# Where tokens are sorted to their experts: scattered inside the attention loop, or gathered behind it

## The chip, the cores and the metric

The kernel runs on one core of one Trainium2 chip. Its five engines work side by side, each through a list of instructions of its own: TensorE (PE) multiplies matrices, VectorE (DVE), ScalarE (ACT) and GpSimd (POOL) work on tiles of 128 partitions, and SyncE (SP) issues transfers. POOL issues indirect transfers too, which take or put each row of a tile at an address from a list. Engines wait for each other by semaphores. The metric is the device time of one execution in microseconds (us).

## The reference

A block of a transformer on 8 batches of 512 tokens with 128 features: linear attention, then softmax attention with 16 heads of 8, then a mixture of 8 experts of which each token takes the one with the highest gate logit. Cut to what matters here:

```python
x = x + ga * linear_attention(layernorm(x) * (1 + ca) + sa)
h = layernorm(x) * (1 + cb) + sb

y = h + softmax_attention(layernorm(h) * ln1_w + ln1_b) @ w_proj
z = layernorm(y) * ln2_w + ln2_b
logits = z @ gate_w + gate_b                         # 4096 tokens, 8 experts
one_hot = onehot(argmax(logits))
hid = gelu(einsum('td,edh->teh', z, w1))             # 128 -> 512
out = einsum('te,ted->td', one_hot, einsum('teh,ehd->ted', hid, w2))
result = x + gb * (y + out)
```

## The kernel before

The 4096 tokens are 32 tiles of 128 (T = 32, P = 128, D = 128). A first stage, to about 260 us, is the linear attention. The softmax attention is a loop over n = 0 to 31, each n a group of four heads of one batch. In n DVE takes 16 maxima over 512 scores (`maximum`, L1290) for the n two later, PE makes the scores twice (`max_scores` L853, `scores` L874), ACT the exponentials (L1495), PE the products with the values (L885). In n also one tile of tokens, f = n − 4, is finished: DVE divides (`d_normalise`, L1295 and L1297), PE turns it back (`d_turn_back`, L904), projects it, DVE adds it to the tokens (`add`, L1303). POOL then makes that tile's rows (`rows_of`, the sums of the norm through L611 and its scaling at L642, and `row_rest`, L617 to L620), one n later. A row of a token is 384 numbers: the normed token, the factor gb, and the rest of the sum. `d_turn_back` also turns the normed tile f − 2 for its gate logits (`gated`, L396), and so waits for POOL. SP stores each tile's rows to the DRAM tensor token_rows, in the tokens' order (`store`, L423 to L430), from four row buffers.

The last two n have no maxima. Behind the loop, the drain finishes the last four tiles together: DVE statistics (ve4 at L1401), POOL the shift (nm4 at L701, nb4 at L705), ACT the rows, PE the logits, DVE their last addition (L1404).

Then `route`: DVE compares logits, PE counts the tokens ahead of each by fp32 products and, with 32 products of 128 x 128 matrices, turns the places into a list of tokens in the experts' order (L1747 to L1812). Each expert's tokens fill tiles of their own, so there are MT = 39 tiles. POOL gathers their rows (L1862), 14 tiles ahead and then one after each scatter of a result to the output (L1867):

```python
for j in range(FIRST_GATHERS):
    gather(j)
...
for j in range(MT):
    scatter(j)
    if j + FIRST_GATHERS < MT:
        gather(j + FIRST_GATHERS)
```

For each tile PE turns it (L1900), DVE scales it (L1735), PE makes the up products from weights that ACT copied (L1907, L1831), ACT the gelu (L1836), PE the down products (L1916), DVE the multiplication and addition (L1741, L1744). The order on each engine is the order in which the code is written; nothing reorders it. Each engine's part of `attention` and of `route` stands in a block, and a block ends for all engines together.

## Time and profile before

| what | us |
|---|---|
| median of three runs | 787.52 (785.67, 787.52, 787.70) |
| the profiled execution, its own time | 785.37 |
| its span from the first to the last instruction | 783.5 |
| PE busy | 652.4 (83%) |
| DVE busy | 604.0 (77%) |
| ACT busy | 493.2 (63%) |
| POOL busy | 435.6 (56%) |

The shares are means over stages with different limits, so a stage's own windows tell more than they do. The first expert tile is turned at 651.92 us, and the last product ends at 772.58. "PEclk" in a window is the part of TensorE's full clock that was granted. "Idle before" is the time that an engine stood before an instruction, with what ended it; a releaser "remote" is one that the trace couldn't find among the core's own work, "issue" is time in which nothing seen was waited for.

### The profile page before, as it was taken

To read this page: it belongs to the slowest core of one execution; us is meant where nothing else is said; L and a number is where in the kernel's file an instruction comes from. 1 tells how busy PE (TensorE), PEld (TensorE's weight loads), DVE (VectorE), ACT (ScalarE), POOL (GpSimd) and SP (SyncE) were. 2 spreads that over 40 slices of the span, in tenths; PEclk is the share of its full clock that TensorE was granted. 3 is DMA by queue.
4 is the path that set the end of the run, shared out by engine and by line. 5 is a ranking of instruction groups with operands and counts; after the bars stand their busy time and mean duration, and the time that the engine had idled before them with its cause. 6 is when DMAs were issued, how large, how long until landed. Compare 5 with 4: busy or idle time off the path is not lost. (4 is left out here: it accounts for less than half of the span.)

```text
span 783.5 us, 16271 instructions
## 1 busy us (share of the span) xinstructions
PE 652.4 (83%) x5448; PEld 341.3 (44%) x5448; DVE 604.0 (77%) x1441; ACT 493.2 (63%) x1005; POOL 435.6 (56%) x963
## 2 busy tenths in 40 slices
PE   4598888998877988999999999999999534667694
PEld 2366656665553122233333233333322324667693
DVE  6788999989779987999999999999991271323242
ACT  3444576666553578888888888888888202424251
POOL 3213656655664463366666676767676617565653
PEclk9699999999998699999999999999999756889898
DMA  6664224423632111363021120303000004232310
GB/s 177 176 208 123 70 66 150 138 74 114 196 90 81 41 42 41 96 213 101 21 72 53 38 86 12 102 22 102 23 22 21 34 26 124 72 89 69 88 54 11
DMA packets 40738, 65.41 MB, mean 83 GB/s; under 512 B 7949, under 2 KB 33648, under 8 KB 37457
## 3 DMA queue, kind: packets, MB, share of 16 engines
q1 hardware_dynamic: 36432, 53.75, 22.2%
q0 software_dynamic: 3744, 9.77, 4.4%
q10 hardware_dynamic: 480, 0.85, 0.5%
q8 instruction: 45, 0.74, 0.4%
q14 instruction: 37, 0.30, 0.1%
HBM read 43.20 MB, written 21.45 MB: 83 GB/s over the span
## 5 line engine op out<-in xcount | busy, mean ns | idle before, releaser
L1495 ACT ACTIVATE arena<-pair 128x512 f32<-128x512 f32 x512 | 281.3, 603 | 48.5 <-PE pair L874 46.5
L1290 DVE TENSOR_REDUCE arena<-bank 128x1 f32<-128x512 f32 x388 | 250.7, 684 | 7.2 <-PE bank L853 6.0
L874 PE MATMUL pair<-q_stack,k_stack 64*128 64x512 bf16 x512 | 161.9, 388 | 7.2 <-ACT arena L1495 6.9
L853 PE MATMUL bank<-k_stack,q_stack 63*128 63x512 bf16 x388 | 137.8, 398 | 8.7 <-DVE arena L1290 5.0
L885 PE MATMUL bank<-arena,values 128*9 128x512 f32 x1024 | 134.8, 599 | 0.2 <-ACT arena L1495 0.2
L611 POOL TENSOR_TENSOR arena<-arena 128x1 f32<-128x1 f32 (+6 forms) x364 | 79.7, 219 | 28.5
L1123 DVE TENSOR_TENSOR arena<-bank,cst 128x512 f32<-128x512 f32 x128 | 82.2, 684 | 15.4 <-PE bank L723 14.8
L1290 DVE TENSOR_REDUCE arena<-pair 128x1 f32<-128x512 f32 x124 | 84.5, 682 | 1.9 <-PE pair L853 1.5
L853 PEld LDWEIGHTS bank<-k_stack,q_stack 63*128 63x128 bf16 x388 | 33.3, 93 | 106.9 <-ACT arena L1500 26.0
L1836 ACT ACTIVATE fq_all<-bank 128x512 f32<-128x512 f32 x39 | 23.2, 594 | 74.3 <-remote 46.0
L874 PEld LDWEIGHTS pair<-q_stack,k_stack 64*128 64x128 bf16 x512 | 42.1, 93 | 59.6 <-ACT arena L1495 37.9
L1735 DVE TENSOR_SCALAR arena<-pair,lnw 128x128 f32<-128x128 f32 x39 | 15.9, 408 | 43.6 <-PE pair L1900 21.4
L853 PE MATMUL pair<-k_stack,q_stack 63*128 63x512 bf16 x124 | 49.0, 395 | 0.5 <-ACT v_all L1517 0.3
L1867 POOL DMA_INDIRECT out_dram<-arena,e_token_u x32 | 32.3, 1008 | 30.8 <-DVE arena L1744 22.4
L1411 ACT ACTIVATE arena<-bank,den_eps 128x512 f32<-128x512 f32 x32 | 21.7, 677 | 42.2 <-PE bank L749 42.1
L1907 PE MATMUL bank<-arena,h_all 128*128 128x128 f32 x312 | 48.0, 305 | 0.0
L1916 PE MATMUL pair<-arena,fq_all 128*128 x208 | 32.5, 306 | 18.4 <-ACT fq_all L1836 15.0
L1907 PEld LDWEIGHTS bank<-arena,h_all 128*128 128x128 f32 x312 | 44.9, 221 | 0.0
L738 PE MATMUL bank<-fq_all,arena 128*128 128x128 f32 x192 | 31.9, 290 | 14.1 <-ACT arena L1411 13.4
L545 POOL TENSOR_SCALAR arena<-arena 128x4 f32<-128x4 f32 x24 | 5.5, 228 | 66.9 <-DVE arena L1159 66.7
L749 PE MATMUL bank<-arena,values 128*9 128x128 f32 x1024 | 41.3, 280 | 0.0
L1916 PEld LDWEIGHTS pair<-arena,fq_all 128*128 128x128 f32 x208 | 29.1, 216 | 20.7 <-issue 20.6
(269 smaller groups left out, 1268.6 us busy)
## 6 DMA issues: line engine op xcount, KB each, us to landing
linear_parts<-arena SPq DMA_DIRECT2D x8, 768.0 KB, 3.7
q_stack<-linear_parts SPq DMA_DIRECT2D x48, 128.0 KB, 3.0
softmax_parts<-arena SPq DMA_DIRECT2D x8, 768.0 KB, 4.0
q_stack<-softmax_parts SPq DMA_DIRECT2D x48, 128.0 KB, 2.9
k_stack<-softmax_parts SPq DMA_DIRECT2D x48, 128.0 KB, 2.9
token_rows<-arena SPq DMA_DIRECT2D x32, 192.0 KB, 1.9
k_stack<-linear_parts SPq DMA_DIRECT2D x42, 128.0 KB, 2.9
arena<-in_L_ffn_w_dram SPq DMA_DIRECT2D x16, 256.0 KB, 4.5
```

What stands on the lines that cost most here:

```text
L611: done(pool.tensor_tensor(half[:, 0:w], src[:, 0:w], src[:, w:2 * w], ALU.add))
L738: pe.matmul(b_nm[:, cols], spad[u][:, c - 1, cols], k.fq_all[:, b * L + c * P:b * L + (c + 1) * P], start=(gg == 0), stop=False, skip_grou ...
L749: last = pe.matmul(b_nm[VW * j:VW * j + E + 1, cols], vp[u][:, c, GH * (2 * hp + gg) + j, :], b_am[:, g % 2, gg, j, :], start=(c == 0), st ...
L853: pe.matmul(bank[:], qs[b % 2][rows, slot, qt * P:(qt + 1) * P], ks[b % 2][rows, slot, :], start=True, stop=True).then_inc(d_s_m, 1)
L874: pe.matmul(b_s[s % len(b_s)][:], ks[u][rows, 2 * g + x, kt * P:(kt + 1) * P], qs[u][rows, 2 * g + x, :], start=True, stop=True).then_inc( ...
L885: last = pe.matmul(b_num[VW * q:VW * q + E + 1, :], vp[b % 2][:, kt, GH * g + q, :], pt[:, kt % 2, q % 2, q // 2, :], start=(kt == 0), sto ...
L1123: dve.tensor_tensor(b_am[:, g % 2, gg], k.tiles(b_at[gg][:], GH), k.rep(k.causal, GH), ALU.mult).then_inc(s_am, 1)
L1290: dve.reduce_max(mx[:, m % 2, col:col + 1], bank[:], AX).then_inc(d_s_mr, 1)
L1495: act.activation(pt[:, kt % 2, x, half, :], b_s[s % len(b_s)][:], ACT.Exp, scale=SCALE).then_inc(d_s_e, 1)
L1867: pool.indirect_dma_start(out_rows, rows_at(token_u, j), yo[j], None, bounds_check=T * P - 1, oob_is_err=False).then_inc(s_sc, 16)
L1907: last = pe.matmul(b_up[j % R3][:, c * P:(c + 1) * P], w1c[j % R4][:, c * P:(c + 1) * P], xt[j % R4], start=True, stop=True)
L1916: last = pe.matmul(b_dn[j % R3][:, 0:D], hid[j % R4][:, c * P:(c + 1) * P], k.w2_all[:, bass.ds(e * HID + c * D, D)], start=(c == 0), stop ...
```

## The change

The DRAM tensor of rows gets eight regions of (T + 1) x 128 rows, one for each expert, and a row one number more, the token's own number. A tile's rows are scattered to their places in the regions as soon as a batch of four tiles has its logits. For this DVE takes seven small operations per batch (`choose`), at n = 10, 14, 18, 22 and 26 one behind each of the first seven maxima, and at n = 30 all seven in a row. PE adds the tokens ahead of each with two fp32 products (`summed`) inside `d_turn_back`, and ACT copies 32 columns more. POOL makes the row numbers (`places`) and scatters (`scatter`), from n = 11 on a tile per n. There are ten row buffers. SP's stores are gone; one store of 8 x 128 padding rows at n = 0 takes their place.

On DVE at n = 10 the order before (h_all holds the tokens, arena and pair or bank the maxima and their scores):

```order
L1303 TENSOR_TENSOR h_all<-h_all,pair 128x136
L1290 TENSOR_REDUCE arena<-bank 128x1 x3
L1290 TENSOR_REDUCE arena<-pair 128x1
L1290 TENSOR_REDUCE arena<-bank 128x1 x2
L1290 TENSOR_REDUCE arena<-pair 128x1
L1290 TENSOR_REDUCE arena<-bank 128x1
```

And now, with L1406 the maxima and L1436 to L1453 the choices of a batch:

```order
L1419 TENSOR_TENSOR h_all<-h_all,pair 128x136
L1406 TENSOR_REDUCE arena<-bank 128x1
L1436 TENSOR_REDUCE d_top<-h_all 128x4
L1406 TENSOR_REDUCE arena<-bank 128x1
L1438 TENSOR_TENSOR d_equal<-h_all,d_top 128x32
L1406 TENSOR_REDUCE arena<-bank 128x1
L1440 TENSOR_TENSOR d_equal<-d_equal,cst 128x32
L1406 TENSOR_REDUCE arena<-pair 128x1
L1442 TENSOR_REDUCE d_top<-d_equal 128x4
L1406 TENSOR_REDUCE arena<-bank 128x1
L1445 TENSOR_TENSOR d_onehot<-d_equal,d_top 128x4x8
```

So the maxima of the n two later stand behind one small operation each.

The drain: the maximum over experts of the last tiles goes in two parts (tiles 24 to 27 with the logits of 26 and 27 made apart, then 28 to 31); `d_turn_back` of tiles 28 and 29 no longer turns the normed tiles 26 and 27, and so doesn't wait for them. The rest of the last four rows moves from POOL to DVE (`end_rows`). In the last two n PE makes four scores ahead, over five banks in place of three. On POOL before, from the end of tile 26's rows to the start of tile 27's:

```order
L642 TENSOR_SCALAR arena<-arena 128x128
L617 TENSOR_TENSOR arena<-h_all,gb_all 128x128
L618 COPY arena<-gb_all 128x128
L620 TENSOR_TENSOR arena<-x_all,arena 128x128
L611 TENSOR_TENSOR arena<-h_all 128x64
```

And now the same place, with L650 the end of tile 26's rows, L657 to L664 the row numbers of tiles 20 to 23, and L674 four scatters:

```order
L650 TENSOR_TENSOR arena<-x_all,arena 128x128
L657 TENSOR_TENSOR d_products<-arena,d_onehot 128x32
L661 TENSOR_TENSOR d_products<-d_products 128x4x4
L661 TENSOR_TENSOR d_products<-d_products 128x4x2
L661 TENSOR_TENSOR d_products<-d_products 128x4
L664 CAST d_places_u<-d_products 128x4
L674 DMA token_rows<-arena,d_places_u 33792x385 x4
L640 TENSOR_TENSOR arena<-h_all 128x64
```

Tile 27's first operation (L640) moved behind ten others.

In place of the routing chain stands a table of 23 small DVE operations (`table`): which tile belongs to which expert, and at which row it begins. Where an expert's last tile isn't full, it begins earlier and takes rows again that the tile before had; `drop` sends their results outside the output. In the experts' stage POOL before:

```order
L1862 DMA v_all<-token_rows,e_fetch_u 128x384 x10
L1862 DMA x_all<-token_rows,e_fetch_u 128x384 x4
L1867 DMA out_dram<-arena,e_token_u 4096x128
L1862 DMA x_all<-token_rows,e_fetch_u 128x384
L1867 DMA out_dram<-arena,e_token_u 4096x128
```

And now the beginning of SP's part, which reads a row number into a register (L1944) and loads 128 rows in one piece (L1947), 20 tiles ahead:

```order
L1944 TENSOR_LOAD e_offset_i
L1944 ISA x2
L1947 ISA
L1947 DMA v_all<-token_rows 128x385
L1944 TENSOR_LOAD e_offset_i
L1944 ISA x2
L1947 ISA
L1947 DMA v_all<-token_rows 128x385
```

The loads went from POOL to SP, and POOL keeps the 39 scatters of results (L2003), one after another.

The diff, cut to its core:

```diff
...
+SLOTS = 10
+ROW = 3 * D + 1
+REGION = (T + 1) * P
...
-        k.rows_dram = nc.dram_tensor("token_rows", [T * P, 3 * D], F32).ap()
+        k.rows_dram = nc.dram_tensor("token_rows", [NE * REGION, ROW], F32).ap()
...
+        def row_slot(f):
+
+
+            i = (f + 6) % SLOTS
+            return rows_low[:, i] if i < C else rows_high[:, i - C]
+
+        def dispatched(f):
+
+
+            return (f - 6) // C if f >= 6 and f % C == 2 and f < END else -1
+
         def gated(f):
 
-            return LAG <= f < END + LAG
+            return LAG <= f < END
...
-                    if n >= G + LAG:
-                        store(n - G - LAG)
-                for f in range(END - LAG, T):
-                    store(f)
+                    if n == 0:
+                        sp.wait_ge(d_s_pf, 1)
+                        sp.dma_start(k.rows_dram.rearrange("(e r) w -> e r w", e=NE)[:, 0:P, :].rearrange("e r w -> r e w"),
+                                     rows_low[:, 0].unsqueeze(1).to_broadcast([P, NE, ROW])).then_inc(d_s_pd, 16)
...
+                    done(pool.tensor_copy(row[:, 3 * D:ROW], k.ids[:, f:f + 1]))
...
+                def places(b):
+
+                    pool.wait_ge(d_s_fe, C * b + 7)
+                    chosen = k.e_oh[:, :, 1:C + 1].rearrange("p e t -> p t e")
+                    done(pool.tensor_tensor(k.e_prod[:], k.tiles(d_ot[:, 2, 2 * D:2 * D + C * NE], C), chosen, ALU.mult))
+                    after()
+                    w = NE // 2
+                    while w:
+                        done(pool.tensor_tensor(k.e_prod[:, :, 0:w], k.e_prod[:, :, 0:w], k.e_prod[:, :, w:2 * w], ALU.add))
+                        after()
+                        w //= 2
+                    pool.tensor_copy(k.pos_u[:, C * b:C * b + C], k.e_prod[:, :, 0]).then_inc(d_s_po, 1)
+
+                def scatter(f):
+                    pool.wait_ge(d_s_po, f // C + 1)
+                    if f < END:
+                        pool.wait_ge(d_s_xy, f + 1)
+                        pool.wait_ge(d_s_xn, f + 1)
+                    else:
+                        pool.wait_ge(d_s_xe, 4)
+                        pool.wait_ge(d_s_xl, f - END + 1)
+                    pool.indirect_dma_start(k.rows_dram, bass.IndirectOffsetOnAxis(ap=k.pos_u[:, f:f + 1], axis=0),
+                                            row_slot(f), None, bounds_check=NE * REGION - 1, oob_is_err=False
+                                            ).then_inc(k.s_rs[(f + 6) % SLOTS], 16)
...
+                    if n >= 11:
+                        f = n - 11
+                        if f % C == 0:
+                            places(f // C)
+                        scatter(f)
+                for f in range(NB - 11, END - C):
+                    scatter(f)
                 rows_of(END - 1)
...
-                for f in range(END, T):
-                    pool.wait_ge(d_s_xy, f)
-                    pool.wait_ge(k.s_rs[f % C], 16 * (f // C))
-                    row_rest(f)
+                for f in range(END - C, T):
+                    scatter(f)
...
+                def summed(b, out):
+
+                    pe.wait_ge(d_s_cu, b + 1)
+                    pe.matmul(out, k.cst[:, C_BEFORE:C_BEFORE + P], k.e_oh[:, :, 1:C + 1].rearrange("p e t -> p t e"),
+                              start=True, stop=False)
+                    return pe.matmul(out, k.cst[:, C_ONES:C_ONES + P], k.e_cum[:, :, 0:C].rearrange("p e t -> p t e"),
+                                     start=False, stop=True)
...
+                    if dispatched(f) >= 0:
+                        last = summed(dispatched(f), bank[:, 2 * P:2 * P + C * NE])
...
+                def choose(b, i):
+
+                    lg, first = h[:, C * b + LAG:C * b + C + LAG, D:HS], k.cst[:, C_FIRST:C_FIRST + NE]
+                    dve.wait_ge(d_s_dv, choice[0])
+                    if i == 0:
+                        if b == 0:
+                            dve.wait_ge(d_s_di, 1)
+                        if b < B - 2:
+                            dve.wait_ge(d_s_fh, C * b + C + LAG)
+                        chosen(dve.reduce_max(k.e_mx[:], lg, AX))
+                    elif i == 1:
+                        chosen(dve.tensor_tensor(k.e_eq[:], lg, k.e_mx[:].unsqueeze(2).to_broadcast([P, C, NE]), ALU.is_equal))
+                    elif i == 2:
+                        chosen(dve.tensor_tensor(k.e_eq[:], k.e_eq[:], k.rep(first, C), ALU.mult))
+                    elif i == 3:
+                        chosen(dve.reduce_max(k.e_mx[:], k.e_eq[:], AX))
+                    elif i == 4:
+                        wait(dve, d_s_po, b)
+                        chosen(dve.tensor_tensor(k.e_oh[:, :, 1:C + 1].rearrange("p e t -> p t e"), k.e_eq[:],
+                                                 k.e_mx[:].unsqueeze(2).to_broadcast([P, C, NE]), ALU.is_equal))
+                    elif i == 5:
+                        dve.tensor_tensor_scan(k.e_cum[:].rearrange("p e t -> p (e t)"), k.e_mask[:].rearrange("p e t -> p (e t)"),
+                                               k.e_oh[:].rearrange("p e t -> p (e t)"), 0.0, ALU.mult, ALU.add
+                                               ).then_inc(d_s_cu, 1)
+                    elif i == 6:
+                        dve.wait_ge(d_s_cu, b + 1)
+                        chosen(dve.tensor_copy(k.e_oh[:, :, 0], k.e_cum[:, :, C]))
...
+                def placed(b):
+                    dve.wait_ge(d_s_px, b - B + 3)
+                    tokens = k.e_oh[:, :, 1:C + 1].rearrange("p e t -> p t e")
+                    chosen(dve.tensor_tensor(k.e_eq[:], k.tiles(b_num[:, 0:C * NE], C), tokens, ALU.mult))
+                    dve.wait_ge(d_s_dv, choice[0])
+                    chosen(dve.reduce_sum(k.e_pos[:], k.e_eq[:], AX))
+                    dve.wait_ge(d_s_dv, choice[0])
+                    dve.tensor_copy(k.pos_u[:, C * b:C * b + C], k.e_pos[:]).then_inc(d_s_po, 1)
...
+                    total = b_num[:, C * NE:C * NE + NE]
+                    done(dve.tensor_tensor(count[:], total, k.region[:], ALU.subtract))
+                    done(dve.tensor_scalar(limit[:], total, -float(P), None, ALU.add))
+                    after()
+                    done(dve.tensor_tensor(over[:], count[:].unsqueeze(2).to_broadcast([P, NE, T]), k.rep(starts[:, 0:T], NE),
+                                           ALU.is_gt))
+                    after()
+                    done(dve.reduce_sum(used[:], over[:], AX))
+                    after()
+                    done(dve.tensor_tensor_scan(end[:], k.cst[:, C_ONES:C_ONES + NE], used[:], 0.0, ALU.mult, ALU.add))
...
+                    done(dve.tensor_scalar(k.drop[:], expert[:], k.cst[:, C_ROW:C_ROW + 1], float(T * P), ALU.is_gt, ALU.mult))
...
+                                if n >= 10 and n % C == 2 and 4 * kt + j < 7:
+                                    choose((n - 10) // C, 4 * kt + j)
+                        elif n == NB - 2 and kt == 0:
+                            for i in range(7):
+                                choose((n - 10) // C, i)
...
+                end_logits(LAST, LAG, 1)
+                for i in range(7):
+                    choose(B - 2, i)
+                end_rows()
+                placed(B - 2)
+                end_logits(END, C, 2)
+                for i in range(7):
+                    choose(B - 1, i)
+                placed(B - 1)
+                table()
 
...
+                for f in range(LAST, END):
+                    pe.wait_ge(d_s_xn, f + 1)
+                    last = pe.transpose(b_s[2][:, (f - LAST) * P:(f - LAST + 1) * P], row_slot(f)[:, 0:D], k.ident)
+                last.then_inc(d_s_xt, 1)
+                pe.wait_ge(d_s_xc, 1)
+                for f in range(LAST, END):
+                    last = pe.matmul(b_s[1][:, (f - LAST) * NE:(f - LAST + 1) * NE], d_ot[:, f - LAST, D:2 * D], gatew[:],
+                                     start=True, stop=True)
+                last.then_inc(d_s_lp, 1)
+                summed(B - 2, b_num[:, 0:C * NE]).then_inc(d_s_px, 1)
                 for f in range(END, T):
                     c = f % C
                     pe.wait_ge(d_s_xl, f - END + 1)
-                    last = pe.transpose(b_s[0][:, c * P:(c + 1) * P], rows_out[:, c, 0:D], k.ident)
+                    last = pe.transpose(b_s[0][:, c * P:(c + 1) * P], row_slot(f)[:, 0:D], k.ident)
                 last.then_inc(d_s_xt, 1)
-                pe.wait_ge(d_s_xc, 1)
-                for c in range(C):
-                    last = pe.matmul(b_s[1][:, c * NE:(c + 1) * NE], d_ot[:, c, D:2 * D], gatew[:], start=True, stop=True)
+                pe.wait_ge(d_s_xc, 2)
+                for f in range(END, T):
...
+            @block.sync
+            def _(sp):
+                for i in range(SLOTS):
+                    sp.wait_ge(k.s_rs[i], 16 * len(range((i - 6) % SLOTS, T, SLOTS)))
+                for j in range(MT):
+                    first = sp.value_load(k.offset_i[0:1, j:j + 1], min_val=0, max_val=NE * REGION - P)
+                    wait(sp, s_yo, j - XIN + 1)
+                    wait(sp, s_tk, j - XIN + 1)
+                    sp.dma_start(xin[j % XIN], k.rows_dram[bass.ds(first, P), :]).then_inc(s_tr[j % XIN], 16)
...
+                    dve.tensor_tensor(token_u[:, j:j + 1], xin[j % XIN][:, 3 * D:ROW], k.drop[:, j:j + 1], ALU.add
+                                      ).then_inc(s_tk, 1)
...
-                def gather(j):
-                    wait(pool, s_yo, j - XIN + 1)
-                    pool.indirect_dma_start(xin[j % XIN], None, k.rows_dram, rows_at(fetch_u, j),
-                                            bounds_check=T * P - 1, oob_is_err=False).then_inc(s_tr[j % XIN], 16)
 
                 def scatter(j):
                     pool.wait_ge(s_yo, j + 1)
-                    pool.indirect_dma_start(out_rows, rows_at(token_u, j), yo[j], None,
-                                            bounds_check=T * P - 1, oob_is_err=False).then_inc(s_sc, 16)
-
-                for i in range(C):
-                    pool.wait_ge(k.s_rs[i], 16 * (T // C))
-                pool.wait_ge(s_fu, 1)
-                for j in range(FIRST_GATHERS):
-                    gather(j)
-                pool.wait_ge(s_tu, 1)
+                    pool.wait_ge(s_tk, j + 1)
+                    pool.indirect_dma_start(out_rows, bass.IndirectOffsetOnAxis(ap=token_u[:, j:j + 1], axis=0), yo[j],
+                                            None, bounds_check=T * P - 1, oob_is_err=False).then_inc(s_sc, 16)
+
                 for j in range(MT):
                     scatter(j)
-                    if j + FIRST_GATHERS < MT:
-                        gather(j + FIRST_GATHERS)
                 pool.wait_ge(s_sc, 16 * MT)
...
```

## Rows read from the trace of the kernel before

**Rows 1.** Windows: us; busy PE, PEld, DVE, ACT, POOL; PEclk; DMA share; GB/s

```profile
300.00:588.00 288.00, 282.26 (x2032) 87.16 (x2031) 283.91 (x512) 253.66 (x518) 185.35 (x607) 1.00 0.22 68
...
647.10:745.20 98.10, 64.99 (x452) 61.80 (x453) 24.18 (x77) 34.17 (x56) 63.15 (x62) 0.81 0.31 89
...
751.00:770.00 19.00, 18.25 (x164) 18.02 (x163) 7.99 (x26) 10.03 (x17) 10.58 (x11) 1.00 0.16 47
```

**Rows 2.** ACT's grouped waits (us, times, longest), 640 to 750, then 750 to 784

```profile
ACT fq_all L1836 <- remote: 46.0, 11, 10.1
...
ACT fq_all L1836 <- PE bank L1907: 10.5, 9, 2.5
```

**Rows 3.** Timeline of one expert tile: start us, us, instruction [idle before <-releaser]

```profile
684.95 1.06 PE L1907 MATMUL bank<-arena,h_all 128*128 128x128 f32 x8
...
689.29 1.03 POOL L1862 DMA_INDIRECT v_all<-token_rows,e_fetch_u  x1 [0.30 <-issue]
...
691.36 0.60 ACT L1836 ACTIVATE fq_all<-bank 128x512 f32<-128x512 f32 x1 [5.90 <-remote]
```

**Rows 4.** Timeline, first and last product of the experts' stage on PE

```profile
651.92 0.45 PE L1900 MATMUL pair<-cst,v_all 128*128 128x128 f32 x1 [6.22 <-DMA v_all<-token_rows,e_fetch_u]
...
771.43 1.15 PE L1916 MATMUL pair<-arena,fq_all 128*128 x8 [0.60 <-ACT fq_all L1836]
```

**Rows 5.** Timeline of PE, up products of three tiles

```profile
693.97 1.92 PE L1907 MATMUL bank<-arena,h_all 128*128 128x128 f32 x8
...
749.01 1.06 PE L1907 MATMUL bank<-arena,h_all 128*128 128x128 f32 x8
...
768.87 1.06 PE L1907 MATMUL bank<-arena,h_all 128*128 128x128 f32 x8
```

**Rows 6.** Timeline of DVE from the last logits through the routing

```profile
628.11 0.19 DVE L1404 TENSOR_TENSOR h_all<-h_all,pair 128x32 f32<-128x32 f32 x1 [6.47 <-PE pair L1114]
629.19 0.42 DVE L1747 TENSOR_REDUCE f_mx<-h_all 128x32 f32<-128x256 f32 x1 [0.89 <-PEq L412]
...
644.86 0.48 DVE L1796 TENSOR_TENSOR f_past<-cst,f_ends 128x312 f32<-128x312 f32 x1
...
646.87 0.18 DVE L1811 CAST e_fetch_u<-f_fetch 128x39 uint32<-128x39 f32 x1
646.97 0.18 DVE L1812 CAST e_token_u<-f_token 128x39 uint32<-128x39 f32 x1
```

**Rows 7.** Timeline of DVE in the softmax loop

```profile
572.41 0.69 DVE L1290 TENSOR_REDUCE arena<-bank 128x1 f32<-128x512 f32 x1
573.02 0.25 DVE L1295 RECIPROCAL arena<-bank 128x16 f32<-128x16 f32 x1
573.30 0.29 DVE L1297 TENSOR_TENSOR arena<-bank,arena 128x128 f32<-128x128 f32 x1
573.51 0.68 DVE L1290 TENSOR_REDUCE arena<-bank 128x1 f32<-128x512 f32 x1
574.11 0.68 DVE L1290 TENSOR_REDUCE arena<-pair 128x1 f32<-128x512 f32 x1
```

**Rows 8.** Timeline of PE and POOL in the drain

```profile
616.58 0.47 PE L904 MATMUL bank<-cst,arena 128*128 128x128 f32 x1 [3.48 <-POOL arena L642]
...
621.72 0.23 POOL L701 TENSOR_SCALAR arena<-arena 128x4 f32<-128x4 f32 x1 [4.01 <-DVE arena L1401]
...
623.10 0.20 POOL L705 TENSOR_TENSOR arena<-arena 128x4 f32<-128x4 f32 x1
```

**Rows 9.** Timeline of SP's queue, and the page's DMA issues (KB each, us to landing)

```profile
239.29 0.59 SPq L209 DMA_DIRECT2D k_stack<-softmax_parts  x1
...
token_rows<-arena SPq DMA_DIRECT2D x32, 192.0 KB, 1.9
```

**Rows 10.** Timeline of POOL, first and last of a tile's row work

```profile
578.74 0.32 POOL L611 TENSOR_TENSOR arena<-h_all 128x64 f32<-128x64 f32 x1 [2.01 <-DVE h_all L1303]
...
586.82 0.45 POOL L620 TENSOR_TENSOR arena<-x_all,arena 128x128 f32<-128x128 f32 x1
```

More of the change, by code:

```diff
@@ L293, in attention @@
         ve4, nm4, rs4, nb4 = d([C]), d([C]), d([C]), d([C])
-        rows_out = k.tiles(k.a_space[:, 5504 - 3 * D * C:], C)
+        rows_low = k.tiles(k.a_space[:, 5504 - ROW * C:], C)
+        rows_high = k.tiles(k.b_space[:, T * D:T * D + ROW * (SLOTS - C)], SLOTS - C)
+        count, limit, used, end, base, shifted = (d([NE]) for i in range(6))
+        over, past, own, begin = d([NE, T]), d([MT, NE]), d([MT, NE]), d([MT, NE])
+        expert, offset = d([MT]), d([MT])
         h = k.h_tiles
@@ L984, in step @@
                     ahead = n + 2 < NB
-                    scores(n, kt, 0)
+                    if not ahead:
+                        for i in range(4):
+                            scores(n, kt, i)
+                    if ahead:
+                        scores(n, kt, 0)
                     if ahead:
@@ L1764, in _ @@
-                done(dve.reduce_sum(used[:], over[:], AX))
-                after()
-                done(dve.tensor_tensor_scan(end[:], k.cst[:, C_ONES:C_ONES + NE], used[:], 0.0, ALU.mult, ALU.add))
-                after()
-                done(dve.tensor_tensor(base[:], end[:], used[:], ALU.subtract))
-                after()
-                done(dve.tensor_scalar(base[:], base[:], float(P), None, ALU.mult))
-                dve.wait_ge(s_pr, 2)
-                done(dve.tensor_tensor(row[:], k.tiles(k.bank[0][:, 0:T * NE], T), sums[:].rearrange("p e t -> p t e"),
-                                       ALU.add))
@@ L1796, in _ @@
-                done(dve.tensor_tensor(past[:], across(INDEX[:, 0:MT], NE), k.rep(end[:], MT), ALU.is_ge))
-                after()
-                done(dve.reduce_sum(expert[:], past[:], AX))
-                after()
-                done(dve.tensor_scalar(expert[:], expert[:], float(NE - 1), None, ALU.min))
-                after()
-                dve.tensor_copy(expert_i[:], expert[:]).then_inc(s_ex, 1)
-                dve.wait_ge(s_tk, 1)
-                done(dve.tensor_scalar(token[:], k.bank[2][:, MT:2 * MT], -float(P), float(T * P), ALU.mult, ALU.add))
```

302 lines of the change are left out of this document (151 added, 151 removed).

## The prediction

> **What bounds the kernel now.** I read the grouped waits first, then windows over the stages, then the timeline of each stage's first and last instruction. Three stages matter. In the softmax attention DVE is busy 283.91 of 288.00 us and PE 282.26 [rows 1]: DVE's maxima (L1290) set the pace, and whatever DVE gets more there is paid. In the experts' stage nobody is full. Between 647 and 745 us PE is busy 64.99 of 98.10 us, DVE 24.18, ACT 34.17, and POOL, which only issues indirect transfers there, 63.15 [rows 1]. The waits say who is late: ACT's gelu (L1836) stands 46.0 us, in 11 waits, with a releaser that the trace can't name ("remote") [rows 2]. One of them in full [rows 3]: PE's eight up products end by the records at 684.95 + 1.06 = 686.0, POOL issues an indirect transfer at 689.29, and ACT begins the gelu at 691.36, after 5.90 us of idle. The result was made and seen five microseconds late. I find this only while POOL alternates gathers (L1862) and scatters (L1867), each 1.03 us with 0.30 before it, so 1.33 us apart [rows 3].
>
> The stage runs from 651.92 to 771.43 + 1.15 = 772.58 [rows 4]: 120.7 us for 39 tiles, 3.09 each. Toward its end the gathers are used up, and from 750 on the gelu waits only for PE's products, with the releaser named, 10.5 us in 9 waits [rows 2]. From the up products at 749.01 to those at 768.87 ten tiles pass in 19.86 us, 1.99 each [rows 5], with scatters still going out; PE is then busy 18.25 of 19.00 us and its clock is granted whole, against 0.81 before [rows 1]. So the gap between 3.09 and 1.99 is what the stage loses. The remaining piece is the routing chain between the last logits (628.11 + 0.19 = 628.30 [rows 6]) and the first transposition at 651.92, which stood 6.22 us for a gathered tile [rows 4]: 23.6 us.
>
> **The change part by part, against the profiled execution's 785.37 us.** The runs' median, 787.52, stands 2.15 above it, and I add that at the end.
>
> Choosing the expert moves into the loop: seven small DVE operations per batch of four tiles, for five batches between maxima, 35 in all; a sixth batch's seven fall where no maxima are left, at nothing. The trace of before shows one pair woven so: a reciprocal and a multiplication between two maxima, which begin 573.51 − 572.41 = 1.10 us apart [rows 7]; two maxima with nothing between lie 574.11 − 573.51 = 0.60 apart, so the pair added 0.50, or 0.25 each. Two small casts of the routing follow 0.10 after one another [rows 6]. These are the ends; I take 0.17, as the new ones have 4 to 40 columns and the pair 16 and 128: **+6.0** (3.5 to 8.8). Each waits for the one before it, which a maximum of 0.69 us covers.
>
> PE sums the choices of a batch with two fp32 products more inside the turning back. One small fp32 product is 0.47 us [rows 8]; five batches make 4.7 us at most, PE has 5.7 us to spare in the stretch [rows 1], and values or scores behind them come later only where no bank is ahead: **+1.0** (0 to 2.5).
>
> SP's 32 stores (1.9 us each until landed [rows 9]) leave the loop. None is waited for, so nothing is won. In their place POOL gets a copy of 0.2 us and a scatter per tile and five small operations per batch. A tile's row work takes 586.82 + 0.45 − 578.74 = 8.53 us and POOL then stands 2.01 us [rows 10], so the period is 10.54. Four periods, with 1.2 us for the seven choices, are 43.4 us; POOL's part is 4 × (8.53 + 0.2 + 1.33) + 1.5 for the places + about 1 for copying values = 42.7. It just fits, and the cover for all scatters is 0.7 us in 43. I cost it at nothing; if it is gone, the second rival prices it. The pad store on SP stands where SP is idle. POOL's new preparations stand ahead of the loop, where POOL waits for DVE's linear attention, and cost nothing either.
>
> The drain is reordered. PE no longer waits 3.48 us at 616.58 for tile 27's rows [rows 8]. But the chain to the last shift goes over POOL: it stood 4.01 us for DVE at 621.72 and finished the shift at 623.10 + 0.20 [rows 8]; now five small operations and four scatters (1.5 + 5.3 us) stand ahead of tile 27's row work. Tile 26's ends two periods after the one shown, 578.74 + 2 × 10.54 + 8.53 = 608.3 [rows 10]; that puts the row work's end near 623.5 and the shift at 625.2, 1.9 late; with what POOL has fallen behind by then I take **+3** (−4.6 if PE's 3.48 and a part of POOL's wait are all won, +8 if POOL is five late). Eight more scatters follow the shift, beside DVE's table.
>
> The routing chain: before, 23.6 us. Now from the logits: seven choices at 0.22 (a 32-column addition was 0.19 [rows 6]) = 1.5; three small products, 3 × 0.47 [rows 8] = 1.4; the places 0.7; the table of 23 operations, 11 over 39 × 8 or 8 × 32 numbers at 0.48, two reductions at 0.42 and ten small ones at 0.18 (all from [rows 6]), with gaps 8.4; a barrier 0.89 [rows 6]; SP's issue 0.59 and the landing 1.9 [rows 9]. SP's loading of a row number into a register isn't in the trace; between nothing and the 1.03 us of an indirect issue [rows 3] I take 0.5. Sum 15.9, so **−7.7** (−10 to −4). The 32 × 32 permutation with its matmuls is gone. The last scatters of rows, from 626 on, eight at 1.33 with a wait for the last places at 634, land at about 641, ahead of the first load at 643.
>
> The experts: POOL has 39 scatters and no gather; SP, idle before, loads each tile directly at about 1.1 us (0.59 + 0.5), with 20 tiles ahead. Hence I expect the pace of 749 to 769 from the start. PE's clock begins low, and an up product of a tile took 1.92 us then, not 1.06 [rows 5]: two tiles at 2 × 1.92 + 0.45 = 4.3 make 8.6. Then 36 × 1.99 = 71.6 to the last up product, and 772.58 − 768.87 = 3.7 behind it: 83.9 against 120.7, **−36.8**. PE's 18.25 of 19.00 leaves 4% at most: −39.7 at best. DVE's one operation more per tile (token numbers, 0.2) has room: 7.99 of 19.00 [rows 1]. What is late next is PE itself.
>
> Sum: 785.37 + 6.0 + 1.0 + 3.0 − 7.7 − 36.8 = 750.9; with 2.15, **753**.
>
> **Rivals.** First, results stay late. What holds PE's results back may be the transfers and not POOL's issuing: the number of transfers, 39 in and 39 out, is the same, each tile in is the same size, and the waits don't say which it is. Against it: the stretch with scatters alone has no such wait to speak of, at 47 GB/s against 89 [rows 1]. Then the stage stays at 120.7 and 785.37 + 6 + 1 + 3 − 7.7 = 787.7, with 2.15 **790**. The Trainium skill, "DMA: Bandwidth & Descriptors", section "Issuing engines are not separate DMA queues", speaks for this one: transfers of all issuers interleave on the same 16 DMA engines, and another issuer saves only issuing time. By that rule alone the sum would be the 790; the trace leaves the DMA engines 69% idle in the stage [rows 1], and so bears out a smaller part of it.
>
> Second, POOL becomes the bound of the attention, and the kernel slower. A scatter cost 1.33 us while DVE was busy a quarter of the time; in the loop DVE is at 98.6% [rows 1], and 24 scatters now stand in POOL's chain ahead of the drain's shift. If each takes x, the end moves by 24 (x − 1.33), less some 4 us of room. The gain of 34.5 is gone at x = 2.9, about as if a scatter were held for 2.3 maxima. Held for three, x = 3.40, it is 24 × 2.07 − 4 = +46: **799**. For it: POOL's margin is 0.7 in 43. Against: POOL's own operations on SBUF run beside these maxima, which read PSUM banks, at 0.32 and 0.45 us [rows 7, 10]. The Trainium skill, "SBUF — State Buffer", section "🔬 SBUF: two separate sides", warns of this: descriptors of transfers issued by POOL aren't written while DVE holds the shared port, 620 ns becoming about 3100. At that 3.10 the estimate would be 24 × 1.77 − 4 = +38, 791; it binds the lock to operations of DVE's faster modes or with two SBUF inputs, which the maxima are not.
>
> Third, half the lateness stays: one indirect transfer per tile still goes out all through, and at 2.5 us per tile the stage gains 18.5 less: **771**.
>
> **How the numbers follow.** The forecast .62, its own range 738 to 768 (pace 1.91 to 2.2, choices 3.5 to 8.8, drain −4.6 to +8). Results late .10; POOL the bound .08; half .17; below 738 .03. The range 736 to 790 leaves out the second rival and the tails. Of this kernel a measurement can tell about 0.3%, 2.4 us, from no change. Faster .82: the forecast, the third and the lower tail. Within 0.3% .06, slower .12: the first rival lies at +2.3 and is split over both, the second is all slower.
>
> **What would show it.** In the changed profile: ACT's remote waits gone from the experts' stage, and 2.0 us per tile nearly from its start with the clock whole; the first transposition 16 us after the last logits; the softmax loop 6 to 7 us longer, DVE still above 98% busy there; the drain's shift about 2 us later than the loop's shift explains, POOL not DVE ahead of it. Wrong would be: gelu waiting as before with POOL at a third of its load (first rival), scatters above 2 us each in the loop with DVE waiting for PE and PE for POOL (second), or SP's register loads pacing the tiles.

## The result, and the profile after

The changed kernel takes 741.79 us (median of 8, 741.15 to 743.90), the kernel before beside it 786.67 (784.55 to 788.81): 0.9435 of it, 95% interval 0.9419 to 0.9452. Forecast were 753 and a range of 736 to 790. In a second job the pair stood at 743.83 and 784.23, ratio 0.948 (0.9467 to 0.9493), so the gain is 40 to 45 us. The profiled execution of the changed kernel took 743.74, its span is 742.0 against 783.5 before, 41.5 less; the ledger below is made on these two spans.

| stretch, by the same instructions in both traces | before | after | change | forecast |
|---|---|---|---|---|
| start to the gate bias on DVE (285.43, 287.12) | 285.4 | 287.1 | +1.7 | 0 |
| to the last addition in the loop (588.92, 593.60) | 303.5 | 306.5 | +3.0 | +7.0 |
| drain, to the end of the last logits (628.30, 640.21) | 39.4 | 46.6 | +7.2 | +3.0 |
| routing, to the first transposition (651.92, 657.48) | 23.6 | 17.3 | −6.3 | −7.7 |
| experts, to the last product (772.58, 734.47) | 120.7 | 77.0 | −43.7 | −36.8 |
| from there to the end | 10.9 | 7.5 | −3.4 | 0 |
| sum | 783.5 | 742.0 | −41.5 | −34.5 |

The first line is the spread between executions: the versions below, with the same code up to there, have 285.5 to 287.8.

The experts' stage, first as a window with the columns of [rows 1] (us; busy PE, PEld, DVE, ACT, POOL; clock; DMA share; GB/s), then ACT's grouped wait for the gelu, which answers to [rows 2], then PE's and POOL's timeline (start, us, instruction):

```profile
656.00:731.00 75.00, 72.85 (x635) 72.59 (x636) 39.48 (x148) 46.69 (x76) 34.01 (x35) 0.96 0.48 132
```

```profile
ACT fq_all L1986 <- PE bank L2022: 23.6, 38, 3.1
```

```profile
657.48 0.45 PE L2015 MATMUL pair<-cst,v_all 128*128 128x128 f32 x1 [14.28 <-DMA v_all<-token_rows]
...
663.33 1.06 PE L2022 MATMUL bank<-arena,h_all 128*128 128x128 f32 x8
...
665.23 1.06 PE L2022 MATMUL bank<-arena,h_all 128*128 128x128 f32 x8
...
731.47 1.06 PE L2022 MATMUL bank<-arena,h_all 128*128 128x128 f32 x8
732.37 2.10 PE L2031 MATMUL pair<-arena,fq_all 128*128 x16
```

```profile
691.49 0.97 POOL L2003 DMA_INDIRECT out_dram<-arena,e_token_u  x1 [0.92 <-issue]
693.38 0.97 POOL L2003 DMA_INDIRECT out_dram<-arena,e_token_u  x1 [0.93 <-issue]
```

The reader is to see that PE is busy 72.85 of 75.00 us, where it was 64.99 of 98.10, that ACT's unnamed 46.0 us are gone, and that the up products come every 1.90 us from the third tile on: (731.47 − 663.33) / 36 = 1.893. POOL now stands 0.93 us between two scatters, where it stood 0.30 [rows 3]. In the drain, the same view for DVE and POOL:

```profile
633.57 0.17 DVE L1648 TENSOR_TENSOR h_all<-h_all,pair 128x16 f32<-128x16 f32 x1 [12.54 <-PE pair L1214]
```

```profile
619.16 1.10 POOL L674 DMA_INDIRECT token_rows<-arena,d_places_u  x1 [0.81 <-POOL d_places_u L664]
620.56 0.99 POOL L674 DMA_INDIRECT token_rows<-arena,d_places_u  x1 [0.31 <-issue]
...
624.12 0.34 POOL L640 TENSOR_TENSOR arena<-h_all 128x64 f32<-128x64 f32 x1
...
634.30 0.20 POOL L783 TENSOR_TENSOR arena<-arena 128x4 f32<-128x4 f32 x1
```

DVE waits 12.54 us for logits that hang on tile 27's rows, and the shift comes at 634.30, not at 623.10 [rows 8]: POOL is the end of that chain.

### The profile page after: what moved, and what is told of

It reads as the page before. It is cut to its first block and busy times, and to the rows that moved or that the text cites. A ratio compares the mean times of both kernels' runs of the same rounds, so it can differ in the third digit from the quotient of the medians.

```text
span 742.0 us, 16686 instructions
## 1 busy us (share of the span) xinstructions
PE 639.4 (86%) x5446; PEld 333.8 (45%) x5446; DVE 611.1 (82%) x1537; ACT 493.5 (67%) x1005; POOL 436.7 (59%) x1006
## 5 line engine op out<-in xcount | busy, mean ns | idle before, releaser
L1752 ACT ACTIVATE arena<-pair 128x512 f32<-128x512 f32 x506 | 278.2, 603 | 50.5 <-PE pair L957 48.1
L1406 DVE TENSOR_REDUCE arena<-bank 128x1 f32<-128x512 f32 x388 | 251.6, 683 | 7.4 <-PE bank L929 6.5
L957 PE MATMUL pair<-q_stack,k_stack 64*128 64x512 bf16 x506 | 158.0, 386 | 5.8 <-ACT arena L1752 4.9
L640 POOL TENSOR_TENSOR arena<-arena 128x1 f32<-128x1 f32 (+6 forms) x364 | 80.3, 221 | 28.5
L1406 DVE TENSOR_REDUCE arena<-pair 128x1 f32<-128x512 f32 x124 | 84.5, 681 | 1.5 <-PE pair L929 1.1
L957 PEld LDWEIGHTS pair<-q_stack,k_stack 64*128 64x128 bf16 x506 | 40.6, 93 | 48.2 <-ACT arena L1752 24.4
L2003 POOL DMA_INDIRECT out_dram<-arena,e_token_u x32 | 31.1, 972 | 43.6 <-DVE arena L1965 25.2
L674 POOL DMA_INDIRECT token_rows<-arena,d_places_u x32 | 34.5, 1079 | 18.6 <-POOL arena L650 5.6
L2022 PE MATMUL bank<-arena,h_all 128*128 128x128 f32 x312 | 42.7, 282 | 0.0
L2022 PEld LDWEIGHTS bank<-arena,h_all 128*128 128x128 f32 x312 | 39.6, 199 | 0.0
L1981 ACT ACTIVATE h_all<-arena 128x512 f32 x39 | 24.6, 630 | 21.2 <-PEq L449 16.4
L814 PEld LDWEIGHTS bank<-fq_all,arena 128*128 128x128 f32 x192 | 27.4, 199 | 23.0 <-ACT arena L1668 17.3
```

The source lines that it names most:

```text
L640: done(pool.tensor_tensor(half[:, 0:w], src[:, 0:w], src[:, w:2 * w], ALU.add))
L674: pool.indirect_dma_start(k.rows_dram, bass.IndirectOffsetOnAxis(ap=k.pos_u[:, f:f + 1], axis=0), row_slot(f), None, bounds_check=NE * REG ...
L814: pe.matmul(b_nm[:, cols], spad[u][:, c - 1, cols], k.fq_all[:, b * L + c * P:b * L + (c + 1) * P], start=(gg == 0), stop=False, skip_grou ...
L957: pe.matmul(score_bank(s)[:], ks[u][rows, 2 * g + x, kt * P:(kt + 1) * P], qs[u][rows, 2 * g + x, :], start=True, stop=True).then_inc(d_s_ ...
L1406: dve.reduce_max(mx[:, m % 2, col:col + 1], bank[:], AX).then_inc(d_s_mr, 1)
L1752: act.activation(pt[:, kt % 2, x, half, :], score_bank(s)[:], ACT.Exp, scale=SCALE).then_inc(d_s_e, 1)
```

## Experiments on the experts' stage

Two theories stood: it is POOL's issuing that makes PE's results late, or it is something in what is moved (the bytes, or rows that lie apart). Four kernels take them to pieces; in each the stage from the first transposition to the last product is to be held against 77.0 us.

**Loads by POOL.** SP's part of `route` is left out, and POOL has:

```diff
+                for j in range(14):
+                    load(j)          # value_load of the row number and pool.dma_start, as SP did
                 for j in range(MT):
                     scatter(j)
+                    if j + 14 < MT:
+                        load(j + 14)
```

> The changed kernel, with the experts' tiles loaded in one piece as before, but issued by POOL in the old pattern (14 ahead, then one after each scatter) and not by SP. Theory: POOL's issuing of a load and a scatter by turns is what made PE's results late; then ACT's unnamed waits come back, the stage from the first transposition to the last product takes 100 to 120 us in place of 77.0, and the time is 765 to 785. Rival (it was the scattered rows that were gathered, not who issues): the rows lie in one piece here too, so the stage stays near 77 and the time at 742 to 746.

Measured: 753.01 us, stage 83.2. Of the 6.2 us most are one wait of ACT, in the one place where scatters had piled up and went out in a row, after the last load. POOL's timeline, and behind it ACT's, whose last column is the idle time with its releaser:

```profile
716.51 0.55 POOL L2001 DMA_DIRECT2D x_all<-token_rows  x1
717.37 1.02 POOL L1994 DMA_INDIRECT out_dram<-arena,e_token_u  x1 [0.30 <-issue]
718.73 0.55 POOL L2001 DMA_DIRECT2D x_all<-token_rows  x1 [0.35 <-DVE arena L1956]
719.60 1.02 POOL L1994 DMA_INDIRECT out_dram<-arena,e_token_u  x1 [0.31 <-DVE e_token_u L1949]
720.92 1.00 POOL L1994 DMA_INDIRECT out_dram<-arena,e_token_u  x1 [0.30 <-DVE arena L1956]
722.23 0.97 POOL L1994 DMA_INDIRECT out_dram<-arena,e_token_u  x1 [0.30 <-issue]
723.51 0.97 POOL L1994 DMA_INDIRECT out_dram<-arena,e_token_u  x1 [0.30 <-issue]
724.79 0.97 POOL L1994 DMA_INDIRECT out_dram<-arena,e_token_u  x1 [0.30 <-issue]
```

```profile
727.46 0.60 ACT L1977 ACTIVATE fq_all<-bank 128x512 f32<-128x512 f32 x1 [5.23 <-remote]
```

So my theory as I had written it falls: POOL may issue a load and a scatter by turns. It may also issue direct loads in a row. At the start of the stage it made 14 of them, 1.15 us apart, and no gelu had an unnamed wait. These are the first and the last of the loads, and the last gelu beside them:

```profile
655.22 0.60 POOL L2001 DMA_DIRECT2D v_all<-token_rows  x1 [5.63 <-issue]
...
670.52 0.54 POOL L2001 DMA_DIRECT2D x_all<-token_rows  x1 [0.61 <-DVE e_token_u L1949]
```

```profile
669.68 0.60 ACT L1977 ACTIVATE fq_all<-bank 128x512 f32<-128x512 f32 x1 [0.62 <-PE bank L2025]
```

The rival, that it takes scattered rows, doesn't hold either: the spare gathers below read rows that lie in one piece. The two kernels before them try the bytes and POOL's work.

**Every load twice, by SP,** the second into spare buffers.

> The changed kernel, with every one of the experts' tiles loaded twice by SP, the second time into a spare buffer that nobody reads. Theory (POOL's issuing, not the transfers): nothing changes but SP's issuing, 741 to 745, the stage within 2 us of 77.0. Rival (the transfers hold PE's results back): unnamed waits of ACT, the stage 90 us or more, 755 and above.

Measured: 746.43, stage 79.3, no unnamed wait; 0.3 beyond the 2 us that I allowed the stage, and 1.4 above the upper end for the time. Its DMA engines are 88% busy at 259 GB/s from 660 to 700 us, with PE at 39.00 of 40.00:

```profile
660.00:700.00 40.00, 39.00 (x335) 38.39 (x334) 20.20 (x77) 24.41 (x40) 17.15 (x18) 0.97 0.88 259
```

The bytes are not it: before, the share was 0.31 [rows 1].

**An addition on POOL** of 128 x 320 numbers in place of each gather.

> The changed kernel, with one addition of 128 x 320 numbers on POOL (about 1 us) at each place where a gather stood before, so POOL is as busy as then, but issues no more than its 39 scatters. Theory (what counts is the issuing of transfers): 741 to 745, stage near 77.0, no unnamed waits. Rival (a busy POOL is enough, by its accesses to SBUF or by its late scatters): stage above 90 us, 755 and more.

Measured: 744.47, stage 78.6, no unnamed wait, though POOL was busy 34.67 of 40.00 us. A busy POOL is not it.

**Spare gathers.** SP's loads stay, and POOL makes 39 indirect gathers more, at the places of before, from the input tensor into buffers that nobody reads:

```diff
+                for j in range(14):
+                    gather(j)        # pool.indirect_dma_start(spare_rows[j % 10], None, x_rows, ...)
                 for j in range(MT):
                     scatter(j)
+                    if j + 14 < MT:
+                        gather(j + 14)
```

> The changed kernel, with 39 indirect gathers more on POOL at their old places, from the input tensor into spare buffers that nobody reads; SP still makes the loads that are used. Theory (POOL's alternating indirect transfers hold PE's results back, even those that nobody needs): ACT's unnamed waits return with 30 us or more, the stage takes 95 to 120 us, the time is 760 to 785. Rival (the gathers were late themselves, as data): nobody waits for these, so the stage stays at 77 to 80 and the time at 742 to 746.

Measured: 793.60, stage 123.5, both above the ranges of the theory: all that the change had won is lost, to transfers that nobody waits for. Their rows lie in one piece in DRAM, and SP's loads are there as in the changed kernel. ACT's waits are back; the releaser that stands here is a store of the kernel's first stage, a name as empty as "remote":

```profile
ACT fq_all L1990 <- DMA modulation<-arena: 41.3, 11, 7.1
```

Hence a new theory: indirect transfers that follow one another on POOL at 0.30 us, of whichever direction, hold back what PE reports; with POOL's own direct loads or an addition between them, or 0.93 us of rest, they don't. (Two of them then start about 1.9 us apart for most of the stage, and not 1.3.) Two more kernels tell it from "gathers alone do it" and "only taking turns does it".

**Spare scatters** of 128 constant rows to a spare tensor, in place of the spare gathers.

> The changed kernel, with 39 indirect scatters more on POOL, of 128 constant rows into a spare tensor in DRAM, at the old places of the gathers (14 ahead, then one after each scatter of a result). The spare gathers made the stage 123.5 us long, direct loads by POOL 83.2. Theory 1 (any indirect transfers back to back on POOL hold PE's results back): the stage takes 110 to 125 us and the time is 775 to 795. Theory 2 (it needs gathers, that is indirect reading): the stage stays at 77 to 85 and the time at 742 to 752.

Measured: 794.30, stage 124.5, at 98 GB/s in the stage, where the loads issued twice moved 218 at a cost of 2.3 us. So it doesn't take gathers.

**All 39 spare gathers first,** then the scatters.

> The changed kernel with the 39 spare gathers, but all of them ahead of the first scatter of a result, so that no gather stands between two scatters. Theory 1 (indirect transfers back to back hold the results back, whichever way they go): results are late for the 39 x 1.33 = 52 us of the gathers and again while the scatters that have piled up go out; the stage takes 105 to 125 us. Theory 2a (gathers do it, scatters don't): late for the first 52 us alone, the stage 90 to 100 us. Theory 2b (only taking turns of gather and scatter does it): the stage stays at 77 to 80, and only the last scatters end later.

Measured: 793.28, stage 123.0. POOL's timeline from the first to the last gather and to the first scatters, ACT's two waits in it, and two windows:

```profile
652.97 1.06 POOL L2014 DMA_INDIRECT arena<-in_L_attn_x_dram,e_fetch_u  x1 [4.55 <-issue]
654.33 1.00 POOL L2014 DMA_INDIRECT arena<-in_L_attn_x_dram,e_fetch_u  x1 [0.30 <-issue]
...
702.52 1.00 POOL L2014 DMA_INDIRECT arena<-in_L_attn_x_dram,e_fetch_u  x1 [0.30 <-issue]
703.82 1.03 POOL L2007 DMA_INDIRECT out_dram<-arena,e_token_u  x1 [0.30 <-issue]
711.07 1.10 POOL L2007 DMA_INDIRECT out_dram<-arena,e_token_u  x1 [6.22 <-DVE e_token_u L1962]
```

```profile
667.16 0.60 ACT L1990 ACTIVATE fq_all<-bank 128x512 f32<-128x512 f32 x1 [6.04 <-DMA modulation<-arena]
...
707.82 0.60 ACT L1990 ACTIVATE fq_all<-bank 128x512 f32<-128x512 f32 x1 [39.09 <-DMA modulation<-arena]
```

```profile
680.00:705.00 25.00, 0.00 (x0) 0.00 (x0) 0.58 (x2) 0.00 (x0) 19.06 (x20) 0.50 0.78 223
...
730.00:755.00 25.00, 25.00 (x226) 25.00 (x226) 13.85 (x53) 16.14 (x28) 12.96 (x14) 1.00 0.36 106
```

Here the mechanism stands alone. POOL's run of 40 indirect transfers goes from 652.97 to 704.85. Two tiles come through in its first 15 us, then ACT waits 39.09 us for a product, PE has nothing to do from 680 to 705, and 3 us after the run ends all goes on, at 1.9 us a tile, with scatters 0.93 apart. That the whole loss lies in the run's 52 us and none behind it is the course of theory 2a, which the spare scatters rule out, and theory 1 without its second half: the scatters had not piled up, since hardly a tile had been finished.

As far as ACT and DVE show it, only what comes from PE is late. In the trace of before and in the three kernels with 39 indirect transfers more, the long waits whose releaser is unnamed, or named but empty, stand at ACT's gelu and at DVE's scaling and multiplication, which wait for PE. From the first transposition on, ACT's copies of weights, which stand between the gelus, wait 0.44 us at most, and DVE's second additions not at all. So neither ACT nor DVE is held up as a whole.

Nor does every run hold results back. In the drain of the changed kernel POOL makes four scatters in a row, the first two of which stand here, and DVE has a product of PE 0.05 us after its end by the record (642.62 + 0.57 = 643.19):

```profile
638.93 1.11 POOL L674 DMA_INDIRECT token_rows<-arena,d_places_u  x1 [4.43 <-DVE d_places_u L1462]
640.34 0.97 POOL L674 DMA_INDIRECT token_rows<-arena,d_places_u  x1 [0.30 <-issue]
```

```profile
642.62 0.57 PE L1230 MATMUL bank<-d_counts,cst 128*128 128x8 f32 x2
...
643.24 0.21 DVE L1458 TENSOR_TENSOR d_equal<-bank,d_onehot 128x32 f32<-128x32 f32 x1 [1.32 <-PE bank L1230]
```

How long a run must be, and what else must go on beside it, is not shown.

What in the chip is held, PE's products or only the signal that they are done, no row shows; the trace models the ends of products. That stays open.

## Experiments on the loop and the drain

**Choices twice.** Each of the 35 woven operations is followed by one of its form into a spare buffer.

> The changed kernel, with each of the 35 choosing operations between the maxima followed by one of the same form and size into a spare buffer. If such an operation costs 0.085 us there, as the loop's growth of 3.0 us over 35 says, the loop grows by 3 to 4 us again and the time is 743 to 746, at most 2 us less if POOL catches up in the longer loop and the drain gets shorter. Rival (0.17 each, with 3 us won back elsewhere in the loop): the loop grows by 6, 747 to 749.

Measured: 745.40 us. Two additions of DVE mark one turn of the loop; the turn with the choices of the first batch is, in the changed kernel and then with the choices doubled:

```profile
379.04 0.28 DVE L1419 TENSOR_TENSOR h_all<-h_all,pair 128x136 f32<-128x136 f32 x1
379.33 0.69 DVE L1406 TENSOR_REDUCE arena<-bank 128x1 f32<-128x512 f32 x1
379.94 0.17 DVE L1436 TENSOR_REDUCE d_top<-h_all 128x4 f32<-128x32 f32 x1
380.03 0.68 DVE L1406 TENSOR_REDUCE arena<-bank 128x1 f32<-128x512 f32 x1
...
390.39 0.28 DVE L1419 TENSOR_TENSOR h_all<-h_all,pair 128x136 f32<-128x136 f32 x1
```

```profile
378.26 0.29 DVE L1422 TENSOR_TENSOR h_all<-h_all,pair 128x136 f32<-128x136 f32 x1
...
390.74 0.28 DVE L1422 TENSOR_TENSOR h_all<-h_all,pair 128x136 f32<-128x136 f32 x1
```

A turn without choices is 10.54 in all kernels. With seven it is 11.35 here, 11.28 in the mean of five: 0.74 more, 0.105 for each. Maxima with one small operation between begin 0.70 apart (379.33 and 380.03), those with none 0.60 [rows 7]. With fourteen the turn is 12.48 (mean 12.53), so the second seven cost 1.25, 0.18 each: the loop grew by 6.3, as the rival said, and the time by less, since POOL caught up in the longer loop and the drain became 3.7 us shorter (46.6 to 42.9). That the time lay in the range of the theory was luck, as its price was wrong. In the mean of the five turns the first four doubles, which wait by a semaphore for the operation ahead of them, add 0.21 to 0.28 us each; the last three, which don't, add 0.06 to 0.12. They are other operations too, so that it is the wait that costs is likely but not shown. The 0.085 that I had put into the expectation came from the whole stretch, whose first turns were 0.7 us shorter than before, for a reason that I haven't looked for.

**The drain.** Two edits, apart and together: (1) the scatters of tiles 22 and 23 behind the shift, (2) the copies of gb and of the token's number made by ACT, at the same n:

```diff
-                for f in range(NB - 11, END - C):
+                for f in range(NB - 11, END - C - 2):
                     scatter(f)
                 rows_of(END - 1)
...
-                for f in range(END - C, T):
+                for f in range(END - C - 2, T):
                     scatter(f)
...
-                    done(pool.tensor_copy(row[:, D:2 * D], gb))
-                    done(pool.tensor_copy(row[:, 3 * D:ROW], k.ids[:, f:f + 1]))
...
+                    act.activation(row[:, D:2 * D], gb, ACT.Copy).then_inc(d_s_xg, 1)
+                    act.activation(row[:, 3 * D:ROW], k.ids[:, f:f + 1], ACT.Copy).then_inc(d_s_xg, 1)
```

(1): 

> The changed kernel, with the scatters of tiles 22 and 23 moved behind the drain's shift on POOL. Theory (POOL's chain sets the drain's end): the shift comes 2 x 1.28 = 2.6 us earlier, and the time falls by 2 to 2.6, to 739 to 740. Rival (something else ends there at the same time, or the last scatters hold the first load): no change, 741 to 743.

(2): 

> The changed kernel, with the two copies of each row (the factor gb and the token's number) moved from POOL to ACT in the loop. Theory (POOL's 43.6 us per batch against the loop's 42.8 make it lag, and the lag is paid in the drain): POOL's batch falls by 2.0 us, it waits for DVE again, and the drain shortens by 4 to 5 us: 736 to 738. Rival (the lag is hidden, or ACT's 0.5 us per n delay the exponentials and with them PE): no gain, 741 to 746.

Together: 

> Both together: two scatters behind the shift, and the copies on ACT. Theory: the gains add, 2.6 + 4 to 5, so 734 to 736. Rival: the first load then waits for the last scatters of rows or for the table anyway, and only one of the two gains is seen, 737 to 739.

Measured: 741.20, 739.52 and 736.66, beside a kernel before of 784.09. By the profiles the drain (last addition in the loop to the end of the last logits) is 44.1, 41.7 and 39.3 us where it was 46.6: −2.5, −4.9, −7.3, each as theory has it. The times lie 1.2, 1.5 and 0.7 us above the ranges expected. Those start from the changed kernel's time in the first job, and it did not run in this one. So it and the version with both ran once more, side by side:

> The changed kernel once more, to stand beside the next run on the same chip: 740 to 743, ratio to the kernel before 0.943 to 0.946.

> The version with two scatters behind the shift and the row copies on ACT once more, beside the changed kernel on one chip. By the two profiles the drain is 7.3 us shorter, so 7 us less than the run beside it. Rival: part of the 7 us in the profiles was the spread between executions, and by the medians of the first job (5 us, on another chip) only 3 to 5 us are left.

Measured: 743.83 (742.01 to 744.06), 0.8 above what was expected, and 736.41 (734.72 to 737.21). They are 7.4 us apart, and the second is 0.9389 of the kernel before (0.9376 to 0.9402): this version beats both. The shift in the two traces, the changed kernel first:

```profile
633.99 0.20 POOL L783 TENSOR_TENSOR arena<-arena 128x4 f32<-128x4 f32 x1
```

```profile
625.49 0.20 POOL L783 TENSOR_TENSOR arena<-arena 128x4 f32<-128x4 f32 x1
```

It comes 8.5 us earlier, 0.8 of it by an earlier end of the loop, and POOL's margin in the loop, with the two scatters behind the shift, is what buys it. Two first operations of a tile's rows, four turns apart, in the changed kernel:

```profile
404.03 0.31 POOL L640 TENSOR_TENSOR arena<-h_all 128x64 f32<-128x64 f32 x1
...
447.75 0.31 POOL L640 TENSOR_TENSOR arena<-h_all 128x64 f32<-128x64 f32 x1
```

43.72 us where the loop's four turns take 3 × 10.54 + 11.28 = 42.9, and no idle time ahead of either: POOL falls behind by 0.8 us in this batch, and by 0.6 to 0.7 in the next two (43.60).

## Why the prediction held, and which of its terms did not

The time lies in the range, but few terms came out as forecast. By the ledger the experts' stage, the loop and the tail brought 6.9, 4.0 and 3.4 us more than forecast, the drain and the routing 4.2 and 1.4 less. That these errors offset each other in part is luck.

**The experts' stage: right in place, too small.** A steady pace from nearly the start and a clock granted nearly whole (0.96) came as forecast, with SP hidden and no remote waits. The term was short by 6.9 of 43.7 us, and the stage went beyond the −39.7 that the prediction called the best. The pace of 1.99 was read from a stretch that still held a late result, the new one is 1.893, 3.5 us over 36 tiles; from the first transposition to the third tile's up products it took 5.9 us where I had two tiles at the low clock, 8.6; the rest is the last tile, 3.0 for 3.7.

**The reason given for it was not the right one.** I wrote that POOL's alternating gathers and scatters did it. The trace of before spoke against that: in the longest of its 11 waits the product ended at 659.75 + 1.13 = 660.88, and POOL issued gathers alone, 14 in a row from 648.08, until the first scatter at 666.63:

```profile
659.75 1.13 PE L1907 MATMUL bank<-arena,h_all 128*128 128x128 f32 x8
...
666.63 1.02 POOL L1867 DMA_INDIRECT out_dram<-arena,e_token_u  x1 [0.30 <-issue]
...
669.49 0.60 ACT L1836 ACTIVATE fq_all<-bank 128x512 f32<-128x512 f32 x1 [10.13 <-remote]
```

What does it here is a long run of indirect transfers on POOL without rest: scatters alone do (124.5 us), and gathers in a row do (123.0), while direct loads issued by the same POOL by turns with scatters don't (83.2). The forecast held because the change breaks the run, one scatter per 1.9 us.

**First rival, results stay late: out.** Loads made twice cost 2.3 us of stage. The Trainium skill, "DMA: Bandwidth & Descriptors", section "Issuing engines are not separate DMA queues", lets another issuer save only issuing time. The runs agree for direct transfers, which took 77.0 us from SP and 83.2 from POOL; that rule would have left this change at 790, and for indirect transfers back to back the measurement decides: 39 spare ones cost 46 to 48 us of stage.

**Second rival, POOL the bound: by its margin alone.** A scatter in the loop took 1.10 us with 0.37 before it, 1.47 and not 1.33, with DVE busy 283.72 of 288.00 us; far from the 2.9 that would have turned the sum. Nor did DVE's maxima make the difference: the drain's scatter at 638.93, with the maxima over and DVE idle, took 1.11 us behind its wait, and those right behind it 0.97. The lock that the Trainium skill's "SBUF — State Buffer", section "🔬 SBUF: two separate sides", tells of doesn't show beside maxima over PSUM.

**The drain: the step that failed.** I had POOL's batch at 42.7 us against 43.4 for the loop and called the cover 0.7. It is 43.6 to 43.7 against 42.9: each scatter is 0.14 longer, a tile with the places takes 1.8 more than one without where I had 1.5, and the loop's choices cost 0.74 where I had 1.2. With the sign turned, POOL enters the drain late and the term is +7.2, not +3; the upper bound, +8, held it. The experiment that takes 2 us a batch off POOL gives 4.9 of it back.

**The choices: too dear.** +6.0 with +1.0 for PE were forecast, 3.7 measured in the five turns, at the lower bound of 0.10 each that the two casts [rows 6] gave. I took the value between that and the pair [rows 7], and the pair was the wrong neighbour: its second operation waits for its first, and the doubled choices that wait so were the dear ones. PE's two products cost nothing that can be seen.

**Routing:** −6.3 for −7.7. The table took 643.78 to 651.31, 7.5 us (8.4 forecast), but from its end to SP's first load at 654.95 it was 3.6 where I had 1.4. The tail's −3.4 had no term. From the last scatter's issue to the program's end it is 5.8 to 5.9 us in every kernel whose POOL issues only its 39 scatters in the experts' stage, and 8.9 to 9.2 in those where it issues 39 transfers more, direct ones too (9.0). Why wasn't tried.

## What to carry to other kernels

In this kernel indirect transfers on POOL were dear not for the bytes or for POOL's time, but when they followed each other without rest: count how many stand in a row, make those direct that can be, and put direct loads by POOL or other work of POOL between the rest. Loads by SP at the same time don't break the run, as the spare gathers show. Where a trace shows results seen late with no releaser it can name, look at what POOL issues at that time. And an engine that a change brings to within a few per cent of its loop's period is the next bound: price its lag where the loop ends.

## What was not expected of the hardware

A run of 40 indirect transfers on POOL, 1.30 us apart, kept ACT waiting 39.09 us for a product, though direct loads at 259 GB/s left no such wait. Five in a row, 1.3 us apart, were enough for 5.23 us; four in the drain delayed nothing, nor did 14 direct loads by POOL in a row, 1.15 us apart. A small DVE operation between two maxima cost 0.10 us of its 0.17; a second one behind it cost 0.21 to 0.28 where it waited for the first, and 0.06 to 0.12 where it didn't.
